# A hybrid attention network on one core: two runs of 24 steps and a stage between them, rewritten as one run of 48 steps

## What was changed

The two passes become one run of 48 steps (and a closing one) in one block. `stage_b` and `finish` are gone. The retention of sequence b is done in two halves: its norm, projections and rotations inside step 22 + b, and its scores, decay, output, residual and second norm inside step 23 + b; so steps 22 to 26 carry retention work, the middle three of both kinds. These five steps, and the last four, are written out instead of looped, and the five have an order of their own on each engine (the lists below are those of TensorE, GpSimd and VectorE; ScalarE has one too). The load of the next unit's tokens waits in steps 23 to 26 for the second norm of the retention. The final sums and stores are done sequence by sequence in the last steps. The cut diff:

```diff
-        STEPS = DEPTH * B
+        STEPS = 2 * DEPTH * B
+        RET1, RET2 = DEPTH * B - 2, DEPTH * B - 1
...
+        def order_of(ret1, ret2):
+            if not ret1 and not ret2:
+                return (qk_banks(0) + qk_banks(1) + v_banks(0, range(TILES)) + qk_banks(2) + v_banks(1, range(2)) + qk_banks(3)
+                        + v_banks(1, range(2, TILES)) + HIDDEN)
+            return (qk_banks(0) + ret_banks(ret2, "s0", "s1", "s2") + qk_banks(1, (0, 1)) + ret_banks(ret2, "out") + v_banks(0, range(2))
+                    + ret_banks(ret2, "mean2") + ret_banks(ret1, "var") + qk_banks(1, (2, 3)) + v_banks(0, range(2, TILES)) + qk_banks(2)
+                    + ret_banks(ret2, "var2") + ret_banks(ret1, "k") + v_banks(1, range(2)) + ret_banks(ret1, "kr") + qk_banks(3, (0, 1))
+                    + ret_banks(ret1, "qr") + qk_banks(3, (2, 3)) + v_banks(1, range(2, TILES)) + ret_banks(ret1, "v", "q") + HIDDEN)
...
-                    step(FIRST, False, True)
-                    with eng.Fori(FIRST + 1, FIRST + STEPS) as s:
+                    step(0, False, True)
+                    with eng.Fori(1, RET1) as s:
                         step(s, True, True)
-                    step(FIRST + STEPS, True, False)
+                    for s in range(RET1, RET2 + B):
+                        step(s, True, True)
+                    with eng.Fori(RET2 + B, STEPS - B + 1) as s:
+                        step(s, True, True)
+                    for s in range(STEPS - B + 1, STEPS + 1):
+                        step(s, True, s < STEPS)
+                def halves(s):
+                    of = lambda first: s - first if isinstance(s, int) and 0 <= s - first < B else None
+                    return of(RET1), of(RET2)
...
+                            if ret2 is not None:
+                                sp.wait_ge(R["z"].sem, ret2 + 1)
...
+                                next_tokens()
+                        if isinstance(s, int) and s > STEPS - B + 1:
+                            done = s - STEPS + B - 2
+                            sp.wait_ge(R["sum"].sem, done + 1)
+                            sp.dma_start(out[:, columns(done)], xT[:, columns(done)]).then_inc(stored, 16)
...
+                            if ret2 is not None:
+                                next_tokens()
...
+                    half = DEPTH * B
+                    step(half - 3, True, True, hidden_layer=DEPTH - 1)
+                    for dst, src in ((rq, wb["wq"]), (rk, wb["wk"]), (rv, wb["wv"]), (qcos, tabs["ret_qcos"]), (qsin, tabs["ret_qsin"]),
+                                     (kcos, tabs["ret_kcos"]), (ksin, tabs["ret_ksin"]), (decay, tabs["ret_decay"])):
+                        sp.dma_start(dst[:, :], src).then_inc(r_consts, 16)
+                    step(half - 2, True, True)
+                    step(half - 1, True, True, next_layer=0)
+                    step(half, True, True, new_layer=0)
+                    step(half + 1, True, True, hidden_layer=0)
+                    step(half + 2, True, True)
+                    step(half + 3, True, True, next_layer=1)
+                    step(half + 4, True, True, new_layer=1)
...
+                        def ret_mean():
+                            if ret1 is not None:
+                                pe.wait_ge(R["x"].sem, ret1 + 1)
+                                nc.tensor.matmul(f, mean_w[:, :], xT[:, columns(ret1)], start=True, stop=True).then_inc(R["mean"].sem, 1)
...
+                        if ret1 is not None or ret2 is not None:
+                            project(0, (0, 1))
+                            mask_scores(-1)
+                            project(0, (2, 3))
+                            values(-3)
+                            ret_keys_by_queries()
+                            norms(0)
+                            project(1, (0, 1))
+                            ret_out()
+                            scores(-1)
+                            ret_mean()
+                            project_v(0, range(2))
+                            ret_mean2()
+                            values(-2)
+                            ret_var()
+                            project(1, (2, 3))
+                            mask_scores(0)
+                            project_out(0)
+                            project_v(0, range(2, TILES))
+                            norms(1)
+                            project(2, (0, 1))
+                            project_out(2)
+                            scores(0)
+                            project(2, (2, 3))
+                            ret_var2()
+                            values(-1)
+                            project_out(1)
+                            ret_project("k")
+                            project_out(3)
+                            project_v(1, range(2))
+                            ret_project("kr")
+                            norms(2)
+                            mean()
+                            mask_scores(1)
+                            project(3, (0, 1))
+                            ret_project("qr")
+                            scores(1)
+                            project(3, (2, 3))
+                            variance()
+                            project_v(1, range(2, TILES))
+                            values(0)
+                            ret_values()
+                            mask_scores(2)
+                            ret_project("q")
+                            pe.wait_ge(w_ff.sem, before.count(w_ff))
+                            pe.wait_ge(F["xa"].sem, now.count(F["xa"], -1))
+                            hidden("gate", FF, gate_ready)
+                            scores(2)
+                            hidden("val", 0, val_ready)
+                            norms(3)
+                            second()
+                            return
...
+                        if halves(s) != (None, None):
+                            for k in range(3):
+                                add_squares(k)
+                                add_queries(k)
+                                normalise_queries(k)
+                            add_queries(3)
+                            add_squares(3)
+                            normalise_queries(3)
+                        elif cur:
...
+                        def ret_part(name, to, tab):
+                            if ret1 is not None:
+                                dve.wait_ge(R[name].sem, ret1 + 1)
+                                if name == "q":
+                                    dve.wait_ge(R["k_sum"].sem, ret1 + 1)
+                                nc.vector.tensor_tensor(to, bank("ret", 0, name), tab[:, :], ALU.mult).then_inc(R[name + "_part"].sem, 1)
...
+                        if ret1 is not None or ret2 is not None:
+                            ret_decay()
+                            turn(0)
+                            ret_turn_weights()
+                            ret_add()
+                            add_keys(0)
+                            ret_residual()
+                            normalise_keys(0)
+                            ret_centre()
+                            less_maximum(-1)
+                            ret_centre2()
+                            sums(-1)
+                            turn_weights(-1)
+                            turn(1)
+                            ret_norm()
+                            add_keys(1)
+                            normalise_keys(1)
+                            less_maximum(0)
+                            turn(2)
+                            sums(0)
+                            ret_part("k", rqk[:, 1, :], kcos)
+                            residual()
+                            ret_norm2()
+                            turn_weights(0)
+                            ret_part("kr", part[:, :], ksin)
+                            centred()
+                            add_keys(2)
+                            normalise_keys(2)
+                            ret_part("qr", rqk[:, 0, :], qsin)
+                            less_maximum(1)
+                            turn(3)
+                            normed()
+                            sums(1)
+                            evacuate_out()
+                            ret_sum(1, "k_sum", "k", "kr")
+                            add_keys(3)
+                            ret_part("q", part[:, :], qcos)
+                            turn_weights(1)
+                            next_low()
+                            for j in range(3):
+                                gated(j)
+                            ret_sum(0, "q_sum", "q", "qr")
+                            less_maximum(2)
+                            normalise_keys(3)
+                            sums(2)
+                            turn_weights(2)
+                            second_residual()
+                            return
...
+                            if isinstance(s, int) and s > STEPS - B:
```

(116 more changed lines are left out.)

363 lines of the change are left out of this document (183 added, 180 removed).

## What the kernel has to compute

```python
def attn_b(X, W_Q, W_K, W_V):                 # the retention
    Q, K, V = xpos(X @ W_Q), xpos(X @ W_K, downscale=True), X @ W_V
    ret = jnp.einsum('bnd,bmd->bnm', Q, K) * decay_mask(L, 0.96875)
    return ret @ V

def ffn(x, ...):                              # one pass over the layers
    for i in range(6):
        x = attn_layer(shift_tokens(x), Wqkv[i], q_scale[i], k_scale[i], Wo[i]) + x   # 16 heads of 64, window 32
        x = ffn_layer(shift_tokens(x), ln_g[i], ln_b[i], W1[i], b1[i], W2[i], b2[i]) + x
    return x

x = x + attn_a(layernorm(x), ...)
x = x + ffn(layernorm(x), ...)
x = x + attn_b(layernorm(x), W_Q, W_K, W_V)
x = x + ffn(layernorm(x), ...)
```

## Baseline

| | |
|---|---|
| time, median of 3 runs | 3479.34 us (3475.49 to 3481.71) |
| profiled execution, its own time | 3471.86 us |
| its span in the trace | 3470.1 us |
| PE busy | 3145.8 us (91%) |
| DVE busy | 2906.5 us (84%) |
| ACT busy | 2275.1 us (66%) |
| POOL busy | 1816.8 us (52%) |
| mean granted TensorE clock | 0.958 of full speed |

### Its profile

The page is one execution under the profiler, slowest core; times in us unless marked ns, Lnnn a source line. Parts: engine busy times, 40 slices in busy tenths (PEclk is TensorE's granted clock), DMA queues, the critical chain, the costliest instruction groups (busy, mean ns, idle before and its releaser), DMA issues. The chain is left out here.

```text
span 3470.1 us, 71421 instructions
## 1 busy us (share of the span) xinstructions
PE 3145.8 (91%) x25368; PEld 1982.1 (57%) x25560; DVE 2906.5 (84%) x2723; ACT 2275.1 (66%) x3693; POOL 1816.8 (52%) x823
## 2 busy tenths in 40 slices
PE   5768999999999999999956899999999999999996
PEld 3445655656656656666533556666656666566663
DVE  4559998998988998989924899899898898898995
ACT  1146777777777767777612677677777777777773
POOL 5535655555555555565500555555555555555551
PEclk8779999999999999999977999999999999999998
DMA  5434454454454554554411445445445445445442
GB/s 181 165 101 106 110 144 105 111 137 112 114 128 113 118 129 110 122 122 115 101 34 64 101 107 136 116 98 144 113 103 141 113 103 144 107 110 136 115 108 65
DMA packets 273805, 399.34 MB, mean 115 GB/s; under 512 B 75836, under 2 KB 104248, under 8 KB 273720
## 3 DMA queue, kind: packets, MB, share of 16 engines
q1 hardware_dynamic: 273720, 398.48, 46.7%
HBM read 66.34 MB, written 19.92 MB: 25 GB/s over the span
## 5 line engine op out<-in xcount | busy, mean ns | idle before, releaser
L926 POOL TENSOR_TENSOR f_w<-f_w,f_ab 128x1024 f32<-128x1024 f32 x192 | 554.6, 2889 | 545.0 <-DVE f_w L963 545.0
L922 POOL TENSOR_TENSOR f_u<-f_u 128x512 f32<-128x512 f32 x384 | 589.4, 1549 | 452.6 <-ACT f_u L808 451.9
L931 POOL TENSOR_TENSOR f_ab<-f_w,f_rn 128x1024 f32<-128x1024 f32 x192 | 588.1, 3063 | 320.8 <-DVE f_rn L973 309.6
L808 ACT ACTIVATE f_u<-ps 128x512 f32<-128x512 f32 x768 | 467.0, 608 | 126.3 <-PE ps L627 83.9
L809 ACT ACTIVATE f_ab<-ps,f_pa 128x512 f32<-128x512 f32 x768 | 541.2, 705 | 1.2
L963 DVE TENSOR_TENSOR f_w<-f_ab,f_tan 128x1024 f32<-128x1024 f32 x384 | 499.3, 1341 | 5.7 <-POOL f_ab L931 4.6
L683 PE MATMUL ps<-f_tb,f_v 128*64 128x160 f32 (+1 forms) x6144 | 452.6, 301 | 44.9 <-DMA f_tb<-f_pt 43.6
L683 PEld LDWEIGHTS ps<-f_tb,f_v 128*64 128x64 f32 x6144 | 404.4, 140 | 135.6 <-issue 99.9
L625 PE MATMUL ps<-f_xh,f_wh 128*128 128x512 f32 x768 | 379.8, 495 | 78.1 <-ACT f_ab L809 60.7
L820 ACT ACTIVATE ps<-ps 128x512 f32<-128x512 f32 x384 | 204.6, 574 | 358.7 <-PE ps L644 358.7
L662 PEld LDWEIGHTS ps<-f_kb,f_qb 128*32 128x32 f32 x12288 | 338.0, 113 | 158.7 <-issue 119.0
(11 more groups left out here) (169 smaller groups left out, 4903.4 us busy)
## 6 DMA issues: line engine op xcount, KB each, us to landing
f_kb<-f_ab SPq DMA_DIRECT2D x1536, 64.0 KB, 2.0
f_qb<-f_ab SPq DMA_DIRECT2D x768, 128.0 KB, 2.4
f_tb<-f_pt SPq DMA_DIRECT2D x1344, 64.0 KB, 2.0
f_wh<-split_w SPq DMA_DIRECT2D x48, 384.0 KB, 3.4
f_wl<-split_w SPq DMA_DIRECT2D x48, 384.0 KB, 3.5
a_w_raw<-wqkv SPq DMA_DIRECT2D x24, 384.0 KB, 4.0
split_w<-a_w_hi SPq DMA_DIRECT2D x24, 384.0 KB, 2.3
split_w<-a_w_lo SPq DMA_DIRECT2D x24, 384.0 KB, 2.8
```

Source lines behind the costliest of these rows:

```text
L808: nc.scalar.activation(u[:, i, :], bank("qk", g, i), ACT.Square).then_inc(sq_done.sem, 1)
L922: nc.gpsimd.tensor_tensor(u[:, 2 * i + 1, :], u[:, 2 * i, :], u[:, 2 * i + 1, :], ALU.add).then_inc(sq_sum[i].sem, 1)
L926: nc.gpsimd.tensor_tensor(w[:, 0:2, :], w[:, 0:2, :], ab[:, k % 2, 0:2, :], ALU.add).then_inc(q_sum.sem, 1)
L931: nc.gpsimd.tensor_tensor(ab[:, k % 2, 0:2, :], w[:, 0:2, :], rn[:, 0:1, :].broadcast_to([128, 2, N]), ALU.mult).then_inc(rope_q.sem, 1)
```

## A guess before measuring

The prediction took the kernel inside a pass as bound by TensorE, VectorE close behind. From 3479.3 us it took 169.1 for the change of pass, added 61 for the retention and took 2 for the end: 3369 us, range 3342 to 3402.

## Timing with the edit

New time over old: 0.972, so faster.

The changed kernel takes 3383.05 us (median of 4 runs, 3379.57 to 3385.68), beside 3479.49 us for the kernel before in the same runs: a ratio of 0.972, with an interval of 0.971 to 0.974, 96.4 us less. The forecast was 3369 us.

The account below looks back on a forecast made before the run.

Parts of the forecast that it names:

- The saving: At the change of pass, units 22 and 24 lie 295.2 us apart; in one run 126.1 us, so 169.1 us go.
- every engine mostly waiting: In the retention's own stage between the passes: 107.4 us with engines mostly waiting and the clock at 0.77.
- What the retention takes back: Retention work inside full steps: 48 us of TensorE products for four sequences plus 13 us of waits, 61 us in all.
- new waits: In the steps carrying retention: an estimated 13 us, from threading the retention into the engines' in-order queues.
- five short chains: The retention's chains over three engines, threaded into in-order queues; the source of the estimated 13 us of waits.
- TensorE's work is what sets the length of the merged steps: In the merged steps TensorE has about 2 us to spare, so the retention's products, 12.0 us a sequence, add time.
- The end: At the kernel's end: sums and stores taken out of it may give 2 us more, an estimate.
- The strongest way to the other side: In five merged steps: 21 us latency plus 15 us for queues each, 180 us extra, 3488 us; chance of slower 0.03.

## Afterwards

### Why the forecast held, and which of its terms did not

**The saving.** The forecast was that the drain of the first pass, the retention's own stage and the filling of the second pass leave, 169 us, and that the end gives 2 us more. The kernel with one run of 48 steps and no retention took 3317.3 us, 163.4 us less than the kernel before, the end's saving included. This is the main cause of the outcome. In its trace units 22 and 24 lie 67.1 + 62.5 = 129.6 us apart, in place of 295.2: 165.6 us less. The forecast had 3.5 us more, because it took twice the mean distance of 63.1 us, while the two steps at the change of pass are steps at a layer boundary. The other 4 us or so by which its two terms were too high are not pinned down. It also called every engine mostly waiting in the retention's own stage; its own row has TensorE busy 66.5 of 107.4 us there, at a mean granted clock of 0.77. So the merge did not fill idle time alone: it also moved the retention's products into steps with a clock of 0.92 to 1.00.

**What the retention takes back.** The forecast had 61 us, 48 of them as TensorE's work and 13 as new waits. The sizes were near: by the medians it is 3383.05 - 3317.34 = 65.7 us. In the traces the five steps that carry the retention took 385.5 us with it and 315.5 without. Of these 70.0 us, 52.9 are TensorE's busy time (301.7 to 354.7) and 17.1 its idle time (13.8 to 30.9). A whole sequence costs TensorE 12.0 us at full clock (59.8 to 71.8 in step 25), as forecast; the new waits were put 4 us too low.

The forecast had its waits come from five short chains threaded into the queues. They are not spread like that: two make up 21.6 of the 30.9 us of idle time:

- TensorE stood 11.2 us behind VectorE, which stood 13.5 us at the start of step 22 for tables whose loads were issued behind a whole step's transfers. Issued one step earlier, step 22 was 12.1 us shorter and step 21 was 5.0 us longer; the kernel took 3373.0 us, 10.0 us less.
- TensorE stood four times 2.6 us for one multiplication on VectorE, which freed a PSUM bank late. With that moved as well, the kernel took 3367.5 us, 5.5 us less again (6.7 us in the traces between units 20 and 26). In this kernel the five steps take 364.3 us, and TensorE is idle for only 11.8 of them. The retention then costs 48.7 us in these steps.

The step of the forecast that did not hold is that TensorE's work is what sets the length of the merged steps, with waits on top. With the retention's products cut to a quarter of their columns nothing was gained (3387.2 us): TensorE's busy time fell by 16.9 us and its idle time rose by 20.2 (30.9 to 51.0). With VectorE's operations cut for three of four sequences, 7 us were gained, and with both cuts 7 us. So something else holds the steps as long. Two things were found that can:

- The order of operations. With the special order of steps 22 to 26 and no retention in them, the kernel took 3341.1 us against 3317.3 in the plain order, 23.8 us more by the medians and 32.2 us more between units 20 and 26 of the traces. The forecast did not have this term at all: it took for granted that the layer's own operations go on at 61.6 us a step when others are put between them. But it is not a part of the 65.7 us that can be set beside TensorE's work. In that kernel TensorE waited 17.1 us for the transfers of the queries; in the changed kernel, with the retention's products in the same places, it waited 2.3 us. So the two prices overlap, as far as these waits tell; no run has the retention's work in another order. With VectorE alone put back to the plain order the kernel was no faster, 3358.8 us, so its order alone is not what costs; which part of the special order costs stays open.
- VectorE's work. It was busy 71.7 of the 74.7 us of step 25. The steps with a whole sequence and no layer boundary, 23 and 25, became 4.2 and 3.4 us shorter with both cuts, more than with either alone.

How much each of them would hold back if the other were free is not shown. The cuts were made in the kernel with the two waits in it, the first sequence's operations on VectorE were kept whole, and the shortened products were granted a lower clock in a part of the steps, so they do not bound it tightly.

**A full engine is not the only limit.** TensorE was busy 59.3 of 61.6 us before, and the forecast read that as a bound. With 2.5 to 4.3 us of its busy time taken away a step, the step kept its length, and the granted clock fell from between 0.98 and 1.00 to 0.95 and 0.96 in the three middle steps. A high busy share therefore does not say that less work on that engine gives less time.

**The end.** Sums and stores taken into the last steps were to give 2 us; from the last second residual to the end of the span the traces have 7.1 us before and 4.1 us after, 2.9 us less.

**The strongest way to the other side**, that each of the five steps is stretched by the retention's latency and by queues that run out, 36 us a step, did not come: the five steps took 385.5 us with it and 315.5 us in the kernel without the retention, 14 us a step.

### What to carry to other kernels

Where a stage between two pipelined passes drains them, read the price from the distance of the same operation of the last unit ahead and the first one behind, less the distance of such units in the steady run, and take steps of the same kind for that. Price what is woven into full steps not only by its work: run the steps with the new order and nothing in it as well. Here that cost 24 to 32 us, and the work was 48 to 53; by the waits the two overlap, and to cut the work alone gained nothing. First look for single waits in the trace of the new steps: two edits of a few lines gave 10.0 and 5.5 us. Loads that a new operation needs go well ahead of it in the queue: the Trainium skill, "DMA: Bandwidth & Descriptors", section "Rules for kernel authors", says to issue a DMA early and wait on it late; here the last load's wait was 13.5 us long in the trace, and one step earlier gave 10.0 us. The place matters as well: ahead of a full step's transfers the same loads made that step 5.0 us longer.

### What the runs showed of the hardware

- A quarter of the columns is not a quarter of TensorE's time: a projection of 512 columns took 1.02 us, and of 128 columns 0.38 us. With the products and VectorE's operations both cut so, busy time fell by about 6 us a sequence in steps at full clock (71.8 to 65.7), where 8 had been expected.
- A part of a cut of TensorE's work can be given back by its clock. With the retention's products alone cut, the granted clock in steps 22 to 25 was 0.90, 0.96, 0.96 and 0.95, against 0.92, 0.98, 0.98 and 1.00 with whole products, and busy time fell by 16.9 us, where four times the 6 us would be 24.
- Steps with the same instructions differ at layer boundaries: in unchanged code such steps take about 64 to 69 us in the traces, others 61.6 to 61.9. The 19 steps from unit 0 to 19, which no edit touches, came to between 1202.0 and 1210.4 us in the nine traces of changed kernels, 1203.7 us before. Single profiled executions therefore differ by up to 8 us in parts that no edit touched, and a cause of a few us was only read from the stretch that it acts on, or from medians.
